# Cross attention in a decoder layer: column groups for the attended values, and the maximum as a bias

## The diff under test

The values' matrix for a pair of heads becomes the stationary operand (32 columns), and the turned probabilities the moving one (128 columns), so that each product lands in one of four groups of 32 PSUM partitions and comes out already turned. A second matrix of ones, `heads_on`, gives the denominators in the same layout, repeated over each head's 16 rows. The turning of the output on TensorE and its copies on ScalarE go. The maximum is written negated and used as the bias of sixteen exponentials, one for each head, which read the scores from PSUM; the factor 0.25 moves into the keys. TensorE's order of stages in a step changes.

```diff
-            pool.memset(blk[:], 1.0).then_inc(c_pool, 1)
+            pool.memset(blk[:], SCORE).then_inc(c_pool, 1)
...
-                    pe.wait_ge(csub, freed(t) + 1)
+                    pe.wait_ge(cex, freed(t) + 1)
...
-            def values_of(g, p):
-                pair = SCORED[g]
-                return pe.matmul(ps[:, 5, pair * 2 * VW:(pair + 1) * 2 * VW], cpT[:, g], vb[:, p, pair], start=True, stop=True)
+            def attended(kc, p):
+
+                for at0 in (0, D):
+                    for i in range(PPC):
+                        pair = kc * PPC + i
+                        mm = pe.matmul(ps[i * PAIR:(i + 1) * PAIR, 5, at0 + kc * P:at0 + (kc + 1) * P], heads_on[:] if at0 else vb[:, p, pair], cpT[:, pair],
+                                       start=True, stop=True)
+                return mm
...
-            def turn_o(t, p, k):
...
-                pe.transpose(ps[:, 6, 0:P], octx[:, p, 0:P], ident[:])
-                pe.transpose(ps[:, 6, P:D], octx[:, p, P:D], ident[:]).then_inc(cot, 1)
...
-                pe.matmul(ps[:, 7, 0:YW], oT[:, 0], woT[:, 0], start=True, stop=False)
+                pe.matmul(ps[:, 7, 0:YW], oT[:, p, 0], woT[:, 0], start=True, stop=False)
...
-            pipeline(pe, NT, [(1, cscores), (3, turn_o), (2, cturn_p), (4, positions), (3, project), (2, cattend_first),
-                              (0, cquery), (2, cattend_rest)], unrolled=UNROLLED, drain=False)
+            pipeline(pe, NT, [(1, cscores), (2, cturn_p), (0, cquery), (4, positions), (2, cattend_first),
+                              (3, project), (2, cattend_rest)], unrolled=UNROLLED, drain=False)
...
-            def o_out(t, p, k):
-                act.wait_ge(cot, done(t))
-                act.wait_ge(cy, freed(t) + 1)
-                act.activation(oT[:, 0], ps[:, 6, 0:P], ACT.Copy).then_inc(coca, 1)
-                act.activation(oT[:, 1], ps[:, 6, P:D], ACT.Copy).then_inc(coc, 1)
...
-                act.wait_ge(csub, done(t))
-                act.activation(prob[:, p], prob[:, p], ACT.Exp, scale=0.25).then_inc(cex, 1)
+                act.wait_ge(cmx, done(t))
+                if not is_causal(t):
+                    act.wait_ge(ctp, freed(t))
+                for h in range(HEADS):
+                    own = slice(h * SK, (h + 1) * SK)
+                    ins = act.activation(prob[:, p, own], prob[:, p, own] if is_causal(t) else ps[:, h * SK // 512, h * SK % 512:h * SK % 512 + SK], ACT.Exp,
+                                         bias=hneg[:, p, h:h + 1])
+                ins.then_inc(cex, 1)
...
-                dve.tensor_reduce(hmax[:, p], scored(t, p), AX.X, ALU.max).then_inc(cmx, 1)
+                dve.tensor_reduce(hneg[:, p], scored(t, p), AX.X, ALU.max, negate=True).then_inc(cmx, 1)
...
-                dve.tensor_tensor(prob[:, p].rearrange(heads, k=SK), scored(t, p),
-                                  hmax[:, p].unsqueeze(2).broadcast_to([P, HEADS, SK]), ALU.subtract).then_inc(csub, 1)
...
-                dve.reciprocal(hinv[:, p].unsqueeze(2), pv[:, :, DK:VW]).then_inc(cinv, 1)
+                dve.reciprocal(hinv[:].rearrange(flat), ps[:, 5, D:2 * D]).then_inc(cinv, 1)
...
-                dve.wait_ge(cot, freed(t))
-                dve.tensor_tensor(octx[:, p].rearrange("p (h d) -> p h d", d=DK), pv[:, :, 0:DK],
-                                  hinv[:, p].unsqueeze(2).broadcast_to([P, HEADS, DK]), ALU.mult).then_inc(co, 1)
+                dve.wait_ge(cy, freed(t))
+                dve.tensor_tensor(oT[:, p].rearrange(flat), ps[:, 5, 0:D], hinv[:].rearrange(flat), ALU.mult).then_inc(co, 1)
```

More of the change, by code:

```diff
@@ L25 @@
 SCORED = [hc * (PAIRS // 2) + r * (HPT // 2) + i for r in range(2) for hc in range(KD) for i in range(HPT // 2)]
-VW = DK + 1
+PAIR = 2 * DK
+PPC = PAIRS // KD
 E, K, I = 16, 4, 512
@@ L41 @@
 NEG = -10000.0
-HIDDEN = NEG * 4.0
+SCORE = 0.25
+HIDDEN = NEG
 POOL_SETUP = 30
@@ L235, in decoder_layer @@
         kb = sbe("kb", [P, B * KD, HPT, SK])
-        vb = sbe("vb", [P, B, PAIRS, 2 * VW])
+        vb = sbe("vb", [P, B, PAIRS, PAIR])
+        heads_on = sbe("heads_on", [P, PAIR])
         prob = sbe("prob", [P, 2, S])
@@ L241, in decoder_layer @@
         rinv = sbe("rinv", [P, 2])
-        hmax = sbe("hmax", [P, 2, HEADS])
-        hinv = sbe("hinv", [P, 2, HEADS])
+        hneg = sbe("hneg", [P, 2, HEADS])
+        hinv = sbe("hinv", [P, KD, P])
         lg = sbe("lg", [P, 2, E + 8 - K])
@@ L275, in decoder_layer @@
         cq = sbe("cq", [P, 2, KD, P])
-        octx = sbe("octx", [P, 2, D])
-        oT = sbe("oT", [P, KD, P])
+        oT = sbe("oT", [P, 2, KD, P])
         x1q = sbe("x1q", [P, 2, KD, P])
@@ L365, in decoder_layer @@
         cq_ps = count("cq_ps"); cqc = count("cqc"); cs_ps = count("cs_ps"); first_ok = sem("first_ok"); causal_ok = sem("causal_ok")
-        cmx = count("cmx"); csub = count("csub"); cex = count("cex"); ctp = count("ctp"); ctpa = count("ctpa"); cpca = count("cpca"); cpc = count("cpc"); co_ps = count("co_ps")
-        cinv = count("cinv"); co = count("co"); cot = count("cot"); coca = count("coca"); coc = count("coc")
+        cmx = count("cmx"); cex = count("cex"); ctp = count("ctp"); ctpa = count("ctpa"); cpca = count("cpca"); cpc = count("cpc"); co_ps = count("co_ps")
+        cinv = count("cinv"); co = count("co");
         cy = count("cy"); cbns = count("cbns"); cbna = count("cbna")
@@ L593, in _ @@
             pool.memset(vb[:], 0.0).then_inc(mask_ok, 1)
+            pool.memset(heads_on[:], 0.0).then_inc(mask_ok, 1)
             pool.memset(lg[:, :, E:E + PAD], LOWEST).then_inc(low_ok, 1)
@@ L600, in _ @@
             pool.tensor_copy(tri_r[:], tri[:]).then_inc(mask_ok, 1)
-            pool.wait_ge(mask_ok, 4)
+            pool.wait_ge(mask_ok, 5)
             for b in range(B):
@@ L626, in _ @@
                     rows = slice(a * SK, (a + 1) * SK)
-                    kv = kv_step(pool.tensor_copy(vb[rows, b, :, a * VW:a * VW + DK],
+                    kv = kv_step(pool.tensor_copy(vb[rows, b, :, a * DK:(a + 1) * DK],
                                                   v_sb[rows, b].rearrange("p (g h d) -> p g h d", h=2, d=DK)[:, :, a]), kv)
-                    kv = kv_step(pool.memset(vb[rows, b, :, a * VW + DK:(a + 1) * VW], 1.0), kv)
+                    if b == 0:
+                        kv = kv_step(pool.memset(heads_on[rows, a * DK:(a + 1) * DK], 1.0), kv)
             def root(t, p, k):
@@ L930, in cquery @@
                 if isinstance(t, int) and t == 2:
+                    pe.wait_ge(x1c, done(NT - 2))
                     turn_x1(NT - 1, (NT - 1) % 2, (NT - 1) // 2)
@@ L965, in cturn_p @@
                 pe.wait_ge(cpc, freed(t) + 1)
-                for g in range(PAIRS):
-                    mm = pe.transpose(ps[:, 2 + g // 4, (g % 4) * P:(g % 4 + 1) * P],
+                for pair in range(PAIRS):
+                    g = SCORED.index(pair)
+                    mm = pe.transpose(ps[:, 2 + pair // PPC, (pair % PPC) * P:(pair % PPC + 1) * P],
                                       prob[:, p, g * P:(g + 1) * P], ident[:])
-                    if g == PAIRS // 2 - 1:
+                    if pair == PPC - 1:
                         mm.then_inc(ctpa, 1)
                 mm.then_inc(ctp, 1)
-            def values_of(g, p):
-                pair = SCORED[g]
-                return pe.matmul(ps[:, 5, pair * 2 * VW:(pair + 1) * 2 * VW], cpT[:, g], vb[:, p, pair], start=True, stop=True)
+            def attended(kc, p):
[5 more added lines that the diff above has]
+                return mm
             def cattend_first(t, p, k):
@@ L979, in cattend_first @@
                 pe.wait_ge(co, freed(t) + 1)
-                for g in range(PAIRS // 2):
-                    values_of(g, p)
+                attended(0, p)
             def cattend_rest(t, p, k):
                 pe.wait_ge(cpc, done(t))
-                for g in range(PAIRS // 2, PAIRS):
-                    mm = values_of(g, p)
-                mm.then_inc(co_ps, 1)
-            def turn_o(t, p, k):
[L990 to L993, removed]
-                pe.transpose(ps[:, 6, 0:P], octx[:, p, 0:P], ident[:])
-                pe.transpose(ps[:, 6, P:D], octx[:, p, P:D], ident[:]).then_inc(cot, 1)
+                attended(1, p).then_inc(co_ps, 1)
             def turn_shares(half):
@@ L1013, in project @@
             def project(t, p, k):
-                pe.wait_ge(coca, done(t))
+                pe.wait_ge(co, done(t))
                 if isinstance(t, int) and t == 0:
@@ L1024, in project @@
                 mm.then_inc(x1u, 1)
-                pe.wait_ge(coc, done(t))
-                pe.matmul(ps[:, 7, 0:YW], oT[:, 1], woT[:, 1], start=False, stop=True).then_inc(cy, 1)
+                pe.matmul(ps[:, 7, 0:YW], oT[:, p, 1], woT[:, 1], start=False, stop=True).then_inc(cy, 1)
             def positions(t, p, k):
@@ L1031, in positions @@
                 pe.wait_ge(lcar, freed(t) + 1)
-                pe.wait_ge(coc, done(upto(t, 1)))
```

(33 more changed lines are left out.)

## The computation

```python
x = layernorm(x + self_attention(x))
# cross attention
Q, K, V = proj(x, Wq, S), proj(ctx, Wk, 64), proj(ctx, Wv, 64)     # 16 heads of 16
scores = einsum('bhqd,bhkd->bhqk', Q, K) / sqrt(16)
scores = where(pad == 0, -10000, scores)
scores = where(causal, scores, -10000)
probs = softmax(scores)
out = einsum('bhqk,bhkd->bhqd', probs, V)
x = layernorm(x + out.reshape(B, S, 256) @ Wo.T)
# mixture of experts: 16 experts, 4 of them for each token
logits = x @ router_w + router_b
...
x = layernorm(x + moe(x))
```

## The kernel as it stood

| What | Before |
|---|---|
| Median time | 581.54 us |
| Profiled execution: own time, span | 583.34 us, 581.6 us |
| TensorE busy in the span | 547.9 us (94%) |
| VectorE, ScalarE, GpSimd busy | 68%, 55%, 49% |
| Turns of the cross probabilities, first to last start | 165.6 to 281.8 us |
| 235 to 250 us: TensorE, VectorE, ScalarE busy | 13.67, 10.95, 7.78 us of 15, granted clock 1.00 |
| 265 to 280 us: the same | 14.87, 12.29, 7.32 us of 15, granted clock 1.00 |
| One exponential over 1024 columns (L1339) | 1054 ns |

### Its profile

The page is one execution under the profiler, slowest core; times in us unless marked ns, Lnnn a source line. Parts: engine busy times, 40 slices in busy tenths (PEclk is TensorE's granted clock), DMA queues, the critical chain, the costliest instruction groups (busy, mean ns, idle before and its releaser), DMA issues.

```text
span 581.6 us, 14238 instructions
## 1 busy us (share of the span) xinstructions
PE 547.9 (94%) x4048; PEld 507.3 (87%) x4048; DVE 395.5 (68%) x866; ACT 321.4 (55%) x658; POOL 282.9 (49%) x287
## 2 busy tenths in 40 slices
PE   6999999999998989989979999999999999999884
PEld 5988988888987878778858899999999999999862
DVE  2645656565568746777534598888888888879665
ACT  2424333333345534454455687787787787877605
POOL 6650111110013664655646635766767667675723
PEclk9999999999999988999989999999999999999978
DMA  8799999980000321313848989999999999999395
GB/s 267 250 385 385 385 384 385 387 292 0 1 1 12 106 95 62 117 65 105 274 148 251 282 245 273 264 265 268 256 255 263 267 259 263 265 255 237 43 271 181
DMA packets 91558, 127.49 MB, mean 219 GB/s; under 512 B 6708, under 2 KB 62708, under 8 KB 91528
## 3 DMA queue, kind: packets, MB, share of 16 engines
q1 hardware_dynamic: 76328, 107.23, 55.7%
q0 software_dynamic: 14304, 19.67, 17.1%
q10 hardware_dynamic: 896, 0.23, 0.2%
HBM read 62.59 MB, written 64.52 MB: 219 GB/s over the span
## 4 chain that ended last, share of the span: by engine, by line
PE 79%; DVE 6%; issue 5%; DMA 3%; another core or an unknown queue 2%; ACT 2%; POOL 0%; DVEq 0%; ACTq 0%; POOLq 0%; SPq 0%
PE ps L395 17%; PE ps L396 16%; PE ps L397 16%; PE ps L975 3%; PE ps L902 3%; PE ps L1097 2%; PE ps L1164 2%; PE ps L938 2%; PE ps L1083 2%; DMA expert_sum<-yb,home_row 2%; PE ps L1220 2%; PE ps L959 2%; PE ps L967 1%; PE ps L1019 1%
## 5 line engine op out<-in xcount | busy, mean ns | idle before, releaser
L709 POOL DMA_INDIRECT expert_sum<-yb,home_row x76 | 155.8, 2050 | 81.2 <-DVE home_row L1930 60.9
L395 PE MATMUL ps<-gT_h,w_h 128*128 128x256 f32 x288 | 83.6, 290 | 1.3 <-issue 1.3
L395 PE MATMUL ps<-w_h,h_h 128*128 128x256 f32 x288 | 81.0, 281 | 0.7 <-DVE h_l L1916 0.7
L396 PE MATMUL ps<-w_l,h_h 128*128 128x256 f32 x288 | 81.5, 283 | 0.0
L397 PE MATMUL ps<-w_h,h_l 128*128 128x256 f32 x288 | 81.4, 283 | 0.0
L397 PE MATMUL ps<-gT_h,w_l 128*128 128x256 f32 x288 | 80.6, 280 | 0.0
L396 PE MATMUL ps<-gT_l,w_h 128*128 128x256 f32 x288 | 80.5, 279 | 0.0
L655 POOL DMA_INDIRECT expert_rows<-x_all,idx x64 | 63.8, 997 | 29.7 <-issue 20.9
L1916 DVE TENSOR_TENSOR h_l<-hf,h_h 128x1024 fp32r<-128x1024 f32 x35 | 42.9, 1225 | 29.2 <-ACT h_h L1494 19.4
L635 POOL TENSOR_SCALAR ve<-mv 128x1 f32<-128x1 f32 x16 | 3.5, 219 | 111.5 <-DVE mv L1653 111.5
L1487 ACT ACTIVATE hf<-ps,b1s 128x256 f32<-128x256 f32 x140 | 55.0, 486 | 4.5 <-PE ps L397 4.3
(11 more groups left out here) (300 smaller groups left out, 1428.1 us busy)
## 6 DMA issues: line engine op xcount, KB each, us to landing
expert_rows<-zeros SPq DMA_DIRECT2D x32, 1152.0 KB, 14.4
w1f<-in_L_ffn_w SPq DMA_DIRECT2D x40, 512.0 KB
w2f<-in_L_ffn_w SPq DMA_DIRECT2D x40, 512.0 KB
xg<-expert_rows SPq DMA_DIRECT2D x40, 288.0 KB
expert_sum<-zeros SPq DMA_DIRECT2D x10, 256.0 KB, 9.8
x_all<-in_x SPq DMA_DIRECT2D x8, 256.0 KB, 7.3
expert_sum<-x_all SPq DMA_DIRECT2D x8, 256.0 KB
total<-expert_sum SPq DMA_DIRECT2D x4, 512.0 KB, 6.7
```

The source lines that it names most:

```text
L395: pe.matmul(o, ah, bh, start=first, stop=False)
L396: pe.matmul(o, ah, bl, start=False, stop=False)
L709: pool.indirect_dma_start(out=sums[p], out_offset=bass.IndirectOffsetOnAxis(ap=home_row1[:, t, c:c + 1] if early else home_row[:, p, c:c + ...
```

## On the chip

Change in run time: +2.4%.

The changed kernel takes 594.65 us (median of ten runs, 589.0 to 598.4), the kernel before 581.41 us in the same rounds: a ratio of 1.0241, 95% interval 1.0191 to 1.0291. The ratios in this document are taken over the runs in the fast state alone, so they differ a little from the quotients of the medians. The changed kernel is slower by about 2.4%, and its time is outside the range that was given.

A forecast was written before the change was run, and what follows sets the result against it. No engine was taken as full; TensorE nearly filled the 7.2 us tile. With 7.5 us, 0.3 x 13 = 4 us and about 1 us in the last tile gave 586 us; 585.5 us was predicted, range 573 to 594.

The forecast's parts named there:

- The direction: Whole kernel: slower expected, at chance 0.45, against 0.31 for faster by over 0.5% and 0.24 for within 0.5%.
- the 0.3 us that the longer reciprocal would cost: Cross-attention tile: VectorE's reciprocal adds 1.5 us, the dropped subtraction gives back 1.2; 7.5 us per tile instead of 7.2.
- The forecast's own sum: Whole kernel: 4 us slower over 13 tiles and about 1 us more in the last tile, so 586 us.
- The reciprocal: VectorE, each cross-attention tile: from 16 to 256 columns at 6.5 ns a column, about 1.8 us.
- The period of 7.5 us per tile: Cross-attention stretch, one reciprocal to the next: 7.5 us instead of 7.2, 0.3 x 13 = 4 us slower.
- the reciprocal's chain: VectorE's reciprocal, then normalised output, next logits, mask, head maxima and ScalarE's exponentials: 1.5 us added before 1.2 returns.
- the last tile's chain: Last cross-attention tile: about 1 us more, added to the 4 us of the other tiles.
- The sixteen exponentials: ScalarE, each tile: one exponential of 1.05 us becomes sixteen of 64 columns at 0.10 to 0.2 us, 1.6 to 3.2 us.
- The column groups: TensorE's attended values: 32 instructions instead of 16 (2 us); 1.0 to 1.8 us if four groups overlap, gaining up to 1 us.
- The rival, 573.5 us with the groups abreast and the reciprocal hidden: Cross-attention: TensorE's shorter work sets a 6.6 us period, 573.5 us in all; no own chance, faster by over 0.5% 0.31.

## Looking back

### Why the prediction was wrong in size, and right in direction

**The direction: right.** The forecast was slower, 585.5 us in a range of 573 to 594; measured were 594.65 us, a ratio of 1.0241. The forecast loss was 4 us, the measured one 13.2 us. The direction was in part luck: it rested on the 0.3 us that the longer reciprocal would cost beyond the subtraction saved, and the loss came in the main by another path. The forecast's own sum came to 586 us; 585.5 us was then given, with no term for the difference.

**The main cause.** Two parts of the change together make the loss: the new TensorE order, which puts the projection behind the attended values, and the sixteen exponentials on ScalarE. With the old order put back alone the kernel took 587.21 us (ratio to before 1.0105), with one maximum and one exponential in place of the sixteen alone 591.81 us (1.0170), with both 581.62 us (1.0011, 0.9971 to 1.0050), no different from before. The reciprocal of 256 columns and the column groups were still in that last kernel. How it works shows in one tile of the changed kernel: ScalarE copies the turned probabilities (253.28 to 254.34), then exponentiates from 254.41 to 257.80, and has copied the next query only by 258.38; TensorE loads nothing for 1.5 us and cannot begin the next scores. The projection, which ran ahead of the attended values, now ends at 256.15, and the statistics, the indices and the next reciprocal follow from there. Over 205 to 300 us TensorE waits 11.6 us for the query's copy, which it did not wait for before. With one exponential this wait was gone, but VectorE still waited 27.4 us for the projection; with the old order VectorE's wait fell from 23.3 to 11.0 us, but TensorE still waited 10.0 us for the query. No run moved the query's copy ahead of the exponentials, which would have tested that wait by itself.

**The period of 7.5 us per tile: the step that failed.** The forecast added 0.3 us to 7.2 us for 13 tiles. The undisturbed tile became 8.2 us, and the mean step of the cross pipeline, from the first to the last reciprocal of the denominators, went from 8.3 to 9.07 us (124.5 and 136.0 us over 15 steps), so +0.77 us on 15 steps. What was wrong is the path. The loss was put on the reciprocal's chain alone; the wait of TensorE for the query's copy, 1.5 us at the end of the tile, was left out, as was the projection's new place behind ScalarE's copies. Besides, the undisturbed 7.2 us was taken for all tiles, though the mean was 8.3: one tile of the kernel before, from 207.27 to 218.55 us, took 11.3 us, with the granted clock at 0.66 from 210 to 220 us. The 1 us added for the last tile's chain came close: from the last reciprocal to the end of the span it is 286.98 us before and 287.85 us after.

**The reciprocal: right in size, wrong as the cause.** Forecast were 1.8 us from 6.5 ns a column, measured 1.75 us. But with the reciprocal narrowed to 16 columns (0.25 us) tiles between 200 and 260 us stayed 8.1 to 8.8 us apart, since what it gave back became a longer wait of VectorE for the statistics' input; the 136.0 us of the cross pipeline fell to 130.4 us, not to the 124.5 us of before. So it has a share, but the reciprocal alone does not set the tile. Where order and exponentials are undone, TensorE waits for the experts' mask that VectorE makes behind it (7.1 us over 205 to 290 us), which may be why that kernel is no faster than before.

**The sixteen exponentials: a little over the upper end, and their wait left out.** 1.6 to 3.2 us were estimated from copies of 128 columns; they take 3.39 us, 0.21 us each. That they stand ahead of the query's copy was not in the forecast. The Trainium skill, "ScalarE: Activation LUTs", Rules for kernel authors, budgets about 0.3 us for an instruction with a bias pointer and 0.83 ns an element. The trace agrees with that for the duration of one (364 ns for 64 columns); in a row they overlap and follow each other in 0.21 us.

**The column groups: the estimate held, and the saving went into a wait.** 1.0 to 1.8 us were estimated for 32 instructions. In the tile from 250.14 us the first half of 16 goes out in 0.37 us (253.91 to 254.28), 23 ns each, where eight products of the query, also of 128 columns, go out in 0.97 us. With GpSimd's sends left out the second half too goes out in 0.38 us. TensorE stands still for 0.36 us ahead of the second half and for 0.20 us behind the first; the profile names no releaser for these pauses. The Trainium skill, "TensorEngine Tiling (Array Packing)", Key Properties, says that changing the tiling mode drains the engine. The trace fits this, with 0.33 us also between the scores, which use half the rows, and the turns. Two halves and these two pauses make about 1.3 us per tile, where the sixteen instructions before took 2 us (17.6 us in nine tiles); with the two transposes' 0.28 us (268.67 to 268.95 in one tile of the kernel before) my estimate of the gain is about 1 us, or 0.5 to 0.8 us in tiles where the second half pauses once more. It became waits, such as that for the query's copy: TensorE's busy time in the 150 us from 160 us fell from 136.6 to 118.8 us while the cross pipeline grew longer.

**The rival, 573.5 us with the groups abreast and the reciprocal hidden: not met.** The instructions of the groups do overlap, at 23 ns each, but the new order does not hide the reciprocal: the projection and the statistics now wait behind the attended values, and a tile takes 8.2 us and not 6.6.

**What stays open.** How the loss splits between the order and the exponentials has no single number, since 1.4% and 0.7% alone became 2.3% together. What the reciprocal costs was not settled, nor whether its cost and the column groups' gain cancel in the kernel that ran as fast as before: with the old order and a narrow reciprocal the quickest tiles came in 7.2 us, but the cross pipeline took 129.8 us in a single run with tiles at the lower clock, against 126.8 us with the wide one. No run had the reciprocal narrow or the old order with GpSimd's sends left out.

### What to carry to other kernels

When work is moved off the busiest engine, read the other engines' orders for what now stands ahead of the busiest engine's next input: here a copy of 0.5 us that feeds TensorE stood behind 3.4 us of exponentials. Splitting one instruction into sixteen with a bias each saves a pass of 1.22 us on VectorE and costs 2.3 us on ScalarE. And take the mean of a pipeline's steps, not its best step, as the time to add to.

### What the runs showed that was not expected

While GpSimd's four indirect sends of a tile's rows to the experts are under way, VectorE and ScalarE take up what TensorE has finished late. In the changed kernel VectorE's statistics start 0.41 to 0.98 us after the projection has ended in the eight tiles from 206 to 265 us, and there always 1.04 to 1.17 us after the last send has ended; with the reciprocal narrowed the delay reaches 2.3 us, again 1.09 us after the last send. In seven of these eight tiles TensorE itself pauses 0.22 to 0.48 us among the weight loads of the second half of the attended values, with no releaser; without the sends it does not. With the sends left out the delay is at most 0.04 us, in both kernels. The sends cost the kernel before much: without them it takes 563.31 us against 576.25 us (ratio 0.9785, 0.9759 to 0.9811), its tiles 6.8 us apart with the granted clock at 1.00, where it was 0.94 over the 150 us of the cross pipeline. This ratio holds the sends' own work too, and what the late starts alone cost was not measured. The mechanism stays open. The Trainium skill, "SBUF — State Buffer", tells in SBUF: two separate sides that VectorE and GpSimd share a pair of ports under an exclusive lock, and that TensorE and ScalarE do not wait on anyone. That lock alone does not account for the late starts: with the old order, one exponential and the narrow reciprocal ScalarE too began 1.36 us after it was free, 0.06 us after VectorE and 1.09 us after the last send, on turned probabilities that had ended 3.0 us before.
